# Two attention batches and eight experts on each core: tanh and its table behind the spread, gated projection ahead of the last maxima, sums first, last loads behind the broadcasts

## The chip, the cores and the metric

One Trainium2 chip, all 8 cores, each with 2 of the 16 batches and all the weights; nothing is exchanged between cores. The metric is the device time in microseconds of the slowest core. Before the change the median of three runs is 70.63 us.

## What is computed

The reference, cut to what matters:

```python
# attention: 16 heads of 8, 77 context keys, D = 128, 128 tokens per batch
q = rmsnorm((layernorm(x) @ Wq).heads) * q_gamma
k = rmsnorm((ctx @ Wkv[:, :D]).heads) * k_gamma
attn = softmax(q @ k.T / sqrt(8))
x = x + tanh(g_xattn) * ((attn @ v) @ Wproj)
# router and 8 experts, D_FF = 512, all of them computed for every token
probs = softmax(layernorm(x) @ Wg + bg);  top 2 of 8, weights divided by their sum
h = silu(x @ W1[e] + b1[e]) * (x @ W3[e] + b3[e])
out = sum over e of combine[e] * (h @ W2[e] + b2[e])
x = x + tanh(g_ffn) * out
```

The second x in the lines on router and experts is the normalised one. All is fp32.

## The kernel before

Everything is written out by hand: five engines, each with its own list of instructions in order, and semaphores between them. A wait therefore holds up all that is behind it in the same list.

**Start (lines 443 to 520, 716 to 746).** SP issues the inputs (`in_a` with x, Wq, Wkv and the context; `in_b` with the small tensors; Wproj), then 24 loads of expert weights of 256 KB each (`LOADS`, L244 to L247), of which three are in flight: each waits for the landing of the one three places before it. TensorE runs filler matmuls (`HOLD`) until the inputs are there, then the projections (`mean_w`, `wkv`, `center`, `wc`), the mean squares (`head_w`, `eps_w`), v, and a second stretch of fillers. ScalarE first loads the table of exp and tanh, takes the tanh of the two gates, loads the table of log and exp, and then takes squares, logs and exps for the norms. DVE prepares small matrices, the gated Wproj (`wpg`, `wsum`, `wmean`, `wpc`, L482 to L486), and then k and q (`kg`, `qS`, `kbd`).

**Attention (L353 to L378, L524 to L546, L752 to L850).** For each batch b and each of four groups r of heads: TensorE makes all the products with the keys (`largest`), DVE takes their maxima (L528), TensorE transposes them, ScalarE (batch 0, `max_rows`, L368) or DVE (batch 1, L536) copies them, TensorE makes the scores from `q_blk` (the queries spread by ScalarE over four blocks, `spread`, L360), subtracts the maxima (`less_max`), ScalarE takes the exponential (`prob`, L364), and TensorE makes the weighted values (`weighted`) and the sums (`summed`). DVE divides (`divide`, L542 and L545). `attended` is the output projection minus its mean, added to x minus its mean (`centered`); ScalarE squares it with a running sum (`csum`), GpSimd takes the power -0.5 (`rx`, L294), DVE scales (`normed`, L555), TensorE transposes (`turn_x2`, L795), DVE copies (`x2_copy`, L559).

**Experts (L853 to L945).** The 8 experts are cut into 16 pairs t of two blocks of the hidden dimension. Expert 0 runs in fp32. For the others the weights and the activations are split in a high and a low part (`split_hi` on ScalarE, in part on DVE at L549; `split_lo` on GpSimd, L268), and each product is three matmuls (`three`, L702 to L704). `up_gate(t)` fills two banks, ScalarE takes silu (L411), DVE multiplies (`hidden`, L638), ScalarE and DVE or GpSimd split the result (`high`, `low`, L422, L648, L307), and `down(t)` is added in a bank for each expert. TensorE runs three pairs ahead: up_gate(t+3), then down(t). Two banks take y in turn, so down of expert e waits until DVE has read expert e-2 (`weigh`, L671, then `add`, L680). At which t these stand is set by `ADDED`.

**Routing.** The router's weights `cw` are made on DVE in 11 steps between the first pairs, transposed by TensorE at t=1 (L935), copied by ScalarE (L437), written to DRAM by SP (`c_rows`, L249) and read back as 8 broadcasts over all partitions (`cbc`, L254), which `weigh` needs.

Of the kernel before, what the change touches and what calls it, by code (L numbers as in the profile page):

```python
# [8 lines left out]
NB = BATCHES // CORES  # L9
# [51 lines left out]
WARM = dict(x2=2)  # L61
HOLD = dict(start=(2 * P,) * 3, norm=(4 * P, 4 * P, 2 * P))
# [23 lines left out]
def build(nc, in_a, in_b, in_g, in_w, c_rows, out):  # L86
# [3 lines left out]
    with ExitStack() as stack:  # L90
# [65 lines left out]
        den_ps = [bank[1][:, P:2 * P], bank[5][:, 0:P]]  # L156
# [49 lines left out]
        rows_out = sem("rows_out")  # L206
# [29 lines left out]
        def _(sp):  # L236
# [3 lines left out]
            for i in range(BLK):  # L240
                sp.dma_start(wp_sb[rows(i), :], in_b[:, WP_AT:B_W].rearrange("(r i d) c -> i r d c", r=ROWG, i=BLK)[i]  # L241
                             ).then_inc(wp_in, 16)
            for n, (e, k) in enumerate(LOADS):
# [3 lines left out]
                sp.dma_start(w_raw[:, e, piece(k)], in_w[e, :, piece(k)]).then_inc(w_in[e][k], 16)  # L247
# [12 lines left out]
        def _(pool):  # L260
# [28 lines left out]
            for k in range(NCH):  # L289
                split_lo(1, k)  # L290
# [4 lines left out]
            for k in range(2):  # L295
                split_lo(2, k)
# [16 lines left out]
        def _(act):  # L313
            act.dma_start(gates[:, :], in_g).then_inc(g_in, 16)
            nc.scalar.preload_act_table_set("exp_and_others")
            act.wait_ge(g_in, 16)
            nc.scalar.activation(gates[:, :], gates[:, :], ACT.Tanh).then_inc(tanh_done, 1)
# [39 lines left out]
            def spread(b):  # L357
                act.wait_ge(qS_done, b + 1)
                for i in range(BLK):
# [80 lines left out]
        def _(dve):  # L440
# [564 lines left out]
```

## Time and profile before

| what | value |
|---|---|
| runs | 70.63, 70.63, 70.75 us |
| profiled execution | 70.7 us |
| its spans, slowest and fastest core | 69.1 (core 7) and 68.0 us (core 1) |
| TensorE busy, core 7 | 60.7 us, 88% of the span |
| VectorE (DVE) | 43.0 us, 62% |
| ScalarE (ACT) | 45.1 us, 65% |
| GpSimd (POOL) | 39.0 us, 56% |
| mean granted TensorE clock | 0.991 to 1.000 |

The span goes from the first to the last instruction of a core; the time of the execution is longer by what lies around it. An engine's busy time says little here, since each stage has its own limit: what counts is which wait ended last. In a chain of waits the work is followed back from the last instruction of a core.

### The profile page before, as it was taken

To read this page: it belongs to the slowest core of one execution; us is meant where nothing else is said; L and a number is where in the kernel's file an instruction comes from. 1 tells how busy PE (TensorE), PEld (TensorE's weight loads), DVE (VectorE), ACT (ScalarE), POOL (GpSimd) and SP (SyncE) were. 2 spreads that over 40 slices of the span, in tenths; PEclk is the share of its full clock that TensorE was granted. 3 is DMA by queue.
4 is the path that set the end of the run, shared out by engine and by line. 5 is a ranking of instruction groups with operands and counts; after the bars stand their busy time and mean duration, and the time that the engine had idled before them with its cause. 6 is when DMAs were issued, how large, how long until landed. Compare 5 with 4: busy or idle time off the path is not lost.

```text
span 69.1 us, 1986 instructions; the slowest of 8 cores (68.0 to 69.1 us)
## 1 busy us (share of the span) xinstructions
PE 60.7 (88%) x551; PEld 51.9 (75%) x551; DVE 43.0 (62%) x132; ACT 45.1 (65%) x107; POOL 39.0 (56%) x45
## 2 busy tenths in 40 slices
PE   0799997999999889999997999399999999998910
PEld 0679943246697678999986889299999999997800
DVE  2923697872534642778925767487677786789650
ACT  1648849864590576599959999919888777572000
POOL 4900064700590359967944999999989794700000
PEclk9999999999999999999999999999999999999999
DMA  0763844877878885689971602251415000000002
GB/s 0 173 121 64 284 151 146 235 200 202 204 180 197 237 199 134 159 211 266 158 286 63 160 5 87 69 112 53 142 39 125 5 0 0 0 0 9 0 0 76
DMA packets 5499, 8.21 MB, mean 119 GB/s; under 512 B 744, under 2 KB 2288, under 8 KB 5488
## 3 DMA queue, kind: packets, MB, share of 16 engines
q1 hardware_dynamic: 5344, 8.07, 44.0%
q8 instruction: 5, 0.08, 0.6%
q14 instruction: 6, 0.05, 0.2%
q10 hardware_dynamic: 144, 0.00, 0.1%
HBM read 7.93 MB, written 0.14 MB: 117 GB/s over the span
## 4 chain that ended last, share of the span: by engine, by line
DMA 53%; PE 29%; SPq 8%; DVE 3%; issue 3%; DVEq 0%
DMA w_raw<-in_w 45%; PE bank L702 10%; PE bank L704 9%; PE bank L703 9%; DMA wide<-c_rows 5%; SPq L241 4%; DMA c_rows<-cT 4%; SPq L247 2%; PE bank L707 1%; DVE early L671 1%; DVE wide L638 1%; SPq L239 1%; DVE early L663 1%; SPq L238 1%; SPq L237 1%
## 5 line engine op out<-in xcount | busy, mean ns | idle before, releaser
L268 POOL TENSOR_TENSOR w_lo<-w_raw,w_hi 128x512 fp32r<-128x512 f32 (+1 forms) x21 | 26.0, 1266 | 6.2 <-DVE w_hi L549 4.4
L702 PE MATMUL bank<-x2h,w_hi 128*128 128x256 f32 x56 | 16.1, 288 | 0.5 <-ACT wide L411 0.5
L411 ACT ACTIVATE wide<-bank,b_sb 128x256 f32<-128x256 f32 x32 | 13.4, 471 | 4.7 <-PE bank L704 4.5
L703 PE MATMUL bank<-x2h,w_lo 128*128 128x256 f32 x56 | 15.6, 279 | 0.0
L704 PE MATMUL bank<-x2l,w_hi 128*128 128x256 f32 x56 | 15.6, 279 | 0.0
L702 PEld LDWEIGHTS bank<-x2h,w_hi 128*128 128x128 f32 x56 | 10.6, 188 | 1.2 <-issue 1.2
L326 ACT CAST w_hi<-w_raw 128x512 fp32r<-128x512 f32 (+1 forms) x19 | 11.4, 612 | 0.0
L703 PEld LDWEIGHTS bank<-x2h,w_lo 128*128 128x128 f32 x56 | 10.5, 188 | 0.0
L704 PEld LDWEIGHTS bank<-x2l,w_hi 128*128 128x128 f32 x56 | 10.5, 188 | 0.0
L307 POOL TENSOR_TENSOR hl<-wide,hh 128x512 fp32r<-128x512 f32 (+1 forms) x7 | 7.9, 1141 | 3.8 <-ACT hh L422 3.8
L638 DVE SCALAR_TENSOR_TENSOR wide<-bank,b_sb,wide 128x256 f32<-128x256 f32 x18 | 7.9, 479 | 3.1 <-ACT wide L411 1.8
L702 PE MATMUL bank<-hh,w_hi 128*128 128x256 f32 x26 | 7.6, 292 | 1.4 <-DVE early L671 1.4
L638 DVE SCALAR_TENSOR_TENSOR bank<-bank,b_sb,wide 128x256 f32<-128x256 f32 x14 | 6.2, 487 | 4.1 <-PE bank L704 2.3
L704 PE MATMUL bank<-hl,w_hi 128*128 128x256 f32 x26 | 7.4, 284 | 0.0
L703 PE MATMUL bank<-hh,w_lo 128*128 128x256 f32 x26 | 7.3, 282 | 0.0
L707 PE MATMUL bank<-filler 128*128 128x256 f32 (+1 forms) x12 | 5.2, 589 | 2.2 <-DVE bias_k L458 2.2
L702 PEld LDWEIGHTS bank<-hh,w_hi 128*128 128x128 f32 x26 | 4.9, 190 | 1.9 <-issue 1.8
L364 ACT ACTIVATE wide<-bank 77x512 f32<-77x512 f32 x8 | 4.3, 591 | 2.4 <-PE bank L707 2.4
L707 PEld LDWEIGHTS bank<-filler 128*128 128x128 f32 x12 | 2.9, 259 | 3.5 <-issue 3.1
L648 DVE TENSOR_TENSOR hl<-bank,hh 128x512 fp32r<-128x512 f32 x7 | 4.8, 685 | 0.3 <-ACT hh L422 0.3
L704 PEld LDWEIGHTS bank<-hl,w_hi 128*128 128x128 f32 x26 | 4.9, 189 | 0.0
L703 PEld LDWEIGHTS bank<-hh,w_lo 128*128 128x128 f32 x26 | 4.9, 188 | 0.0
(147 smaller groups left out, 110.2 us busy)
## 6 DMA issues: line engine op xcount, KB each, us to landing
w_raw<-in_w SPq DMA_DIRECT2D x24, 256.0 KB, 3.9
wide<-c_rows SPq DMA_DIRECT2D x8, 128.0 KB, 3.1
a_sb<-in_a SPq DMA_DIRECT2D x1, 270.0 KB, 3.0
a_sb<-in_a SPq DMA_DIRECT2D x1, 128.0 KB, 3.0
out_T<-early SPq DMA_DIRECT2D x1, 128.0 KB, 1.7
b_sb<-in_b SPq DMA_DIRECT2D x1, 116.0 KB, 4.5
wp_sb<-in_b SPq DMA_DIRECT2D x4, 16.0 KB
gates<-in_g ACTq DMA_DIRECT2D x1, 1.0 KB, 3.2
```

Of the source, the lines that this page charges most:

```text
L241: sp.dma_start(wp_sb[rows(i), :], in_b[:, WP_AT:B_W].rearrange("(r i d) c -> i r d c", r=ROWG, i=BLK)[i]).then_inc(wp_in, 16)
L268: nc.gpsimd.tensor_tensor(w_lo[:, slot(e), s], w_raw[:, e, s], w_hi[:, slot(e), s].bitcast(f32), ALU.subtract).then_inc(lo_done[e], 1)
L307: nc.gpsimd.tensor_tensor(hl[:, t % HB, s], hf[:, t % FFB, s], hh[:, t % HB, s].bitcast(f32), ALU.subtract).then_inc(hl_done, units)
L326: nc.scalar.copy(w_hi[:, slot(e), s], w_raw[:, e, s]).then_inc(hi_done[e], 1)
L364: nc.scalar.activation(probs[:, b, r, :], score[b][r][0:KEYS, :], ACT.Exp).then_inc(probs_done, 1)
L411: nc.scalar.activation(hf[:, t % FFB, k * T:(k + 1) * T], up[t][:, k * T:(k + 1) * T], ACT.Silu, bias=b1[:, 2 * t + k:2 * t + k + 1]).then ...
L638: ve.scalar_tensor_tensor(out=gate[t][:, s] if on_vector(t) else hf[:, t % FFB, s], in0=gate[t][:, s], scalar=b3[:, 2 * t + k:2 * t + k + ...
L648: ve.tensor_tensor(hl[:, t % HB, :], gate[t][:, :], hh[:, t % HB, :].bitcast(f32), ALU.subtract).then_inc(low_done, 1)
L702: nc.tensor.matmul(dst, a_hi, b_hi, start=start, stop=False)
L703: nc.tensor.matmul(dst, a_lo, b_hi, start=False, stop=False)
L704: return nc.tensor.matmul(dst, a_hi, b_lo, start=False, stop=stop)
L707: return nc.tensor.matmul(dst, a, b, start=start, stop=stop, **more)
```

## The change

- SP: 21 weight loads in the first list; the three of expert 7 are issued behind the broadcasts 1, 2 and 3.
- GpSimd: `split_lo(1, k)` in the order 1, 2, 0; `split_lo(2, 0)` and `(2, 1)` each behind one `rx`.
- ScalarE: the table of exp and tanh and the tanh leave the start and go behind `spread(0)`; `spread(1)` in two halves around the first two exponentials; `split_hi(1, 0)` behind batch 0's exponentials.
- DVE: the gated projection goes from the start to a place before the last `largest` of batch 1; the reciprocals are split from the products; `normed(0)` stands before the second product; x is added to the accumulator on DVE (`add_x`, at t=5); the sixth `weigh`/`add` at t=14 instead of t=15.
- TensorE: one filler matmul less at the start, none behind `turn_x2(0)`; batch 0's sums before its weighted values; in batch 1 `attended(0)` behind the second sum; no identity matmul for x; the transposes of the routing weights inside up_gate(4) instead of behind it.

```diff
-WARM = dict(x2=2)
-HOLD = dict(start=(2 * P,) * 3, norm=(4 * P, 4 * P, 2 * P))
+HOLD = dict(start=(2 * P,) * 2, norm=(4 * P, 4 * P, 2 * P))
-LOADS = [(1, 0), (1, 1), (0, 0), (0, 1), (0, 2), (1, 2)] + [(e, k) for e in range(2, EXPERTS) for k in range(NCH)]
+LOADS = [(1, 0), (1, 1), (0, 0), (0, 1), (0, 2), (1, 2)] + [(e, k) for e in range(2, EXPERTS - 1) for k in range(NCH)]
+LAST_LOADS = (1, 2, 3)
-ADDED = (6, 7, 9, 11, 13, 15)
+ADDED = (6, 7, 9, 11, 13, 14)
-        den_ps = [bank[1][:, P:2 * P], bank[5][:, 0:P]]
+        den_ps = [bank[0][:, P:2 * P], bank[5][:, 0:P]]
...
                 sp.dma_start(cbc[:, e, :], c_rows[e:e + 1, :].to_broadcast([P, T])).then_inc(c_in[e], 16)
+                if e in LAST_LOADS:
+                    load(EXPERTS - 1, LAST_LOADS.index(e))
...
-            for k in range(NCH):
+            for k in (1, 2, 0):
                 split_lo(1, k)
...
-            for k in range(2):
-                split_lo(2, k)
+                split_lo(2, b)
...
-            nc.scalar.preload_act_table_set("exp_and_others")
-            act.wait_ge(g_in, 16)
-            nc.scalar.activation(gates[:, :], gates[:, :], ACT.Tanh).then_inc(tanh_done, 1)
             nc.scalar.preload_act_table_set("natural_log_exp_and_others")
...
             spread(0)
-            split_hi(1, 0)
-            spread(1)
+            nc.scalar.preload_act_table_set("exp_and_others")
+            act.wait_ge(g_in, 16)
+            nc.scalar.activation(gates[:, :], gates[:, :], ACT.Tanh).then_inc(tanh_done, 1)
             max_rows(0)
+            spread(1, range(2))
             prob(0, 0)
             max_rows(1)
-            for r in range(1, ROWG):
+            prob(0, 1)
+            spread(1, range(2, BLK))
+            for r in range(2, ROWG):
                 prob(0, r)
+            split_hi(1, 0)
...
-            dve.wait_ge(tanh_done, 1)
-            dve.wait_ge(wp_in, 16 * BLK)
-            ve.tensor_scalar(wpg[:, :], wp, gates[:, 0:1], None, ALU.mult).then_inc(wpg_done, 1)
-            dve.wait_ge(wpg_done, 1)
-            link(ve.tensor_reduce(wsum[:, :], wpg[:, :], AX.X, ALU.add))
-            link(ve.tensor_scalar(wmean[:, :], wsum[:, :], 1.0 / D, None, ALU.mult))
-            ve.tensor_scalar(wpc[:, :], wpg[:, :], wmean[:, 0:1], None, ALU.subtract).then_inc(wpc_done, 1)
...
-            for b in range(NB):
-                for r in range(ROWG):
-                    largest(b, r)
+            for r in range(ROWG):
+                largest(0, r)
+            for r in range(ROWG - 1):
+                largest(1, r)
+            dve.wait_ge(tanh_done, 1)
+            dve.wait_ge(wp_in, 16 * BLK)
+            ve.tensor_scalar(wpg[:, :], wp, gates[:, 0:1], None, ALU.mult).then_inc(wpg_done, 1)
+            dve.wait_ge(wpg_done, 1)
+            link(ve.tensor_reduce(wsum[:, :], wpg[:, :], AX.X, ALU.add))
+            link(ve.tensor_scalar(wmean[:, :], wsum[:, :], 1.0 / D, None, ALU.mult))
+            ve.tensor_scalar(wpc[:, :], wpg[:, :], wmean[:, 0:1], None, ALU.subtract).then_inc(wpc_done, 1)
+            largest(1, ROWG - 1)
...
-            divide(0)
-            divide(1)
+            invert(0)
+            divide(0)
+            invert(1)
             normed(0)
+            divide(1)
             x2_copy(0)
...
+            def add_x():
+                dve.wait_ge(base_full, 1)
+                ve.tensor_tensor(acc_ps, acc_ps, xT, ALU.add).then_inc(x_added, 1)
...
+                if t == ADDED[0] - 1:
+                    add_x()
...
             weighted(0, 0)
-            summed(0, 0)
...
+            for r in range(ROWG):
+                pe.wait_ge(probs_done, r + 1)
+                summed(0, r)
             for r in range(1, ROWG):
                 weighted(0, r)
-                summed(0, r)
...
+            summed(1, 0)
+            weighted(1, 0)
+            summed(1, 1)
+            centered(0)
+            attended(0)
+            summed(1, 2)
+            summed(1, 3)
+            for r in range(1, ROWG):
+                weighted(1, r)
             centered(1)
-            mm(acc_ps, ident, xT, stop=False, skip_group_check=True)
+            moved(0)
+            turn_x2(0)
             attended(1)
+            moved(1)
-            warm(WARM["x2"], SPARE)
...
-                    pe.wait_ge(lo_done[e], 2)
+                    pe.wait_ge(lo_done[e], NCH if e == 1 else 2)
                 for m, (dst, full) in enumerate(((up[t], up_full), (gate[t], gate_full))):
+                    if m == 1 and t == EP + 2:
+                        turn_weights()
```

In the new order of batch 1's sums each waits for its own exponential, and `moved(b)` is the product of the gated Wproj with batch b's attention output into the accumulator, which stood behind `attended(1)` for both batches. `turn_weights` holds the two waits and the transposes that stood at t=1 of the loop over the pairs.

## Rows read from the trace of the kernel before

**Rows 1.** Spans of the cores: us, mean granted TensorE clock

```profile
core 0: 69.0 us, clock 1.000
...
core 7: 69.1 us, clock 1.000
```

**Rows 2.** Chain of waits of core 7: start us, us, what

```profile
37.89 2.54 DMA c_rows<-cT
...
45.46 0.12 PE bank L702
```

**Rows 3.** Timeline of ACT, core 7: start us, us, what

```profile
35.75 0.36 ACT L437 COPY cT<-bank 8x256 f32<-8x256 f32 x1 [0.86 <-PE bank L935]
```

**Rows 4.** Chain of waits of core 0

```profile
2.18 9.54 PE bank L707 x36
...
17.97 4.99 PE bank L707 x132
```

**Rows 5.** Timeline of TensorE, core 0, start

```profile
2.18 2.90 PE L707 MATMUL bank<-filler 128*128 128x256 f32 x6 [2.18 <-DVE bias_k L458]
...
4.87 0.63 PE L707 MATMUL bank<-a_sb,mean_w 128*128 128x128 f32 x2
...
5.81 1.06 PE L707 MATMUL bank<-a_sb,center 128*128 128x256 f32 x2
...
7.51 0.72 PE L707 MATMUL bank<-ksq,head_w 128*128 128x154 f32 x2
```

**Rows 6.** Timeline of TensorE, core 7, start

```profile
5.77 0.60 PE L707 MATMUL bank<-a_sb,center 128*128 128x256 f32 x2
```

**Rows 7.** Tile a_sb, core 0

```profile
DMA to landing us min/median/max: 3.0/3.0/3.1
```

**Rows 8.** Timeline of DVE, core 0; in brackets the idle time before and its releaser

```profile
7.45 0.29 DVE L482 TENSOR_SCALAR wpg<-wp_sb,gates 128x128 f32<-128x128 f32 x1 [0.94 <-DMA wp_sb<-in_b]
...
8.50 0.29 DVE L486 TENSOR_SCALAR wpc<-wpg,wmean 128x128 f32<-128x128 f32 x1
...
16.98 0.48 DVE L528 TENSOR_REDUCE m_t<-bank 128x4 f32<-128x308 f32 x1 [0.89 <-PE bank L707]
...
42.66 0.88 DVE L638 SCALAR_TENSOR_TENSOR wide<-bank,b_sb,wide 128x256 f32<-128x256 f32 x2 [0.87 <-ACT wide L411]
...
61.87 0.69 DVE L648 TENSOR_TENSOR hl<-bank,hh 128x512 fp32r<-128x512 f32 x1 [0.26 <-ACT hh L422]
...
63.26 0.41 DVE L671 TENSOR_TENSOR early<-bank,wide 128x256 f32<-128x256 f32 x1
...
63.85 0.43 DVE L680 TENSOR_TENSOR bank<-bank,early 128x256 f32<-128x256 f32 x1 [0.17 <-DVE early L671]
```

**Rows 9.** Timeline of ACT, core 0

```profile
11.23 1.28 ACT L360 ACTIVATE q_blk<-qS,of_row 128x128 f32<-128x128 f32 x4 [0.69 <-DVE qS L501]
...
14.12 0.26 ACT L368 CAST mS<-bank 64x128 fp32r<-64x128 f32 x1
...
29.47 1.28 ACT L398 ACT_TABLE_LOAD   x1
...
30.77 0.84 ACT L411 ACTIVATE wide<-bank,b_sb 128x256 f32<-128x256 f32 x2
...
36.51 0.36 ACT L437 COPY cT<-bank 8x256 f32<-8x256 f32 x1 [0.86 <-PE bank L935]
```

**Rows 10.** Timeline of TensorE, core 0, later

```profile
23.07 0.49 PE L707 MATMUL bank<-wpc,oT 128*128 128x128 f32 x2
...
37.74 0.36 PE L702 MATMUL bank<-x2h,w_hi 128*128 128x256 f32 x1 [0.46 <-ACT wide L411]
...
63.93 0.36 PE L702 MATMUL bank<-hh,w_hi 128*128 128x256 f32 x1 [0.38 <-DVE early L671]
```

**Rows 11.** Timeline of GpSimd, core 0

```profile
18.85 2.57 POOL L268 TENSOR_TENSOR w_lo<-w_raw,w_hi 128x512 fp32r<-128x512 f32 x2 [4.43 <-DVE w_hi L549]
```

**Rows 12.** Busy time by stretch, core 0: PE, PEld, DVE, ACT, POOL, PEclk, DMA share, GB/s

```profile
24.00:26.00 2.00, 1.69 (x11) 1.11 (x10) 0.80 (x4) 1.24 (x5) 0.76 (x2) 1.00 0.74 220
```

More of the change, by code:

```diff
@@ L242, in _, with load @@
                              ).then_inc(wp_in, 16)
+            def load(e, k):
+                sp.dma_start(w_raw[:, e, piece(k)], in_w[e, :, piece(k)]).then_inc(w_in[e][k], 16)
             for n, (e, k) in enumerate(LOADS):
@@ L246, in _ @@
                     sp.wait_ge(w_in[ahead_e][ahead_k], 16)
-                sp.dma_start(w_raw[:, e, piece(k)], in_w[e, :, piece(k)]).then_inc(w_in[e][k], 16)
+                load(e, k)
             sp.wait_ge(cT_done, 1)
@@ L355, in _, with spread @@
             act.wait_ge(row_done, 1)
-            def spread(b):
+            def spread(b, of=range(BLK)):
                 act.wait_ge(qS_done, b + 1)
-                for i in range(BLK):
+                for i in of:
                     nc.scalar.activation(q_blk[:, b, i, :], qS[:, b, :], ACT.Copy, scale=of_row[:, i:i + 1]).then_inc(qb_done[b], 1)
@@ L530, in largest, with invert @@
                                  AX.X, ALU.max, negate=True).then_inc(max_done[b], 1)
[L532 to L534 removed]
+            for r in range(ROWG):
[10 more added lines that the diff above has]
+            largest(1, ROWG - 1)
             dve.wait_ge(mT_full, 3)
             ve.tensor_copy(mS[:, 1, :], mT_ps[1]).then_inc(mS1_done, 1)
+            def invert(b):
+                dve.wait_ge(den_full, b + 1)
+                ve.reciprocal(rden[:, b, :], den_ps[b]).then_inc(rden_done, 1)
             def divide(b):
[L539 to L542 removed]
                 dve.wait_ge(rden_done, b + 1)
@@ L707, in mm @@
                 return nc.tensor.matmul(dst, a, b, start=start, stop=stop, **more)
-            SPARE = bank[0]
-            def warm(n, into):
-                for _ in range(n):
-                    nc.tensor.matmul(into[:, 0:2 * P], filler[:, 0:P], filler[:, 0:2 * P], start=True, stop=True)
             def hold(widths, into):
@@ L779, in summed @@
                     ins = mm(den_ps[b][rows(i), :], ones[:, rows(r)], probs[:, b, r, cols(i)],
-                             start=(r == 0 and b == 1), stop=(r == ROWG - 1), skip_group_check=True)
+                             start=(r == 0), stop=(r == ROWG - 1), skip_group_check=True)
                 if r == ROWG - 1:
@@ L791, in attended, with moved @@
                 mm(c_ps[b], oT[:, b, :], wpc[:, :], start=False, skip_group_check=True).then_inc(c_full, 1)
+            def moved(b):
+                mm(acc_ps[:, cols(b)], wpg[:, :], oT[:, b, :], start=(b == 0), stop=False, skip_group_check=True)
             def turn_x2(b):
@@ L832, in _ @@
             less_max(1, range(ROWG))
+            for r in range(ROWG):
+                pe.wait_ge(probs_done, r + 1)
+                summed(0, r)
             for r in range(1, ROWG):
-                pe.wait_ge(probs_done, r + 1)
                 weighted(0, r)
-                summed(0, r)
-            for r in range(ROWG):
-                pe.wait_ge(probs_done, nth(1, r) + 1)
-                if r == ROWG - 1:
-                    centered(0)
-                summed(1, r)
+            pe.wait_ge(probs_done, nth(1, 0) + 1)
+            summed(1, 0)
+            weighted(1, 0)
+            pe.wait_ge(probs_done, nth(1, 1) + 1)
+            summed(1, 1)
+            centered(0)
+            attended(0)
+            pe.wait_ge(probs_done, nth(1, 2) + 1)
+            summed(1, 2)
+            pe.wait_ge(probs_done, nth(1, 3) + 1)
+            summed(1, 3)
+            for r in range(1, ROWG):
                 weighted(1, r)
-            attended(0)
             centered(1)
-            mm(acc_ps, ident, xT, stop=False, skip_group_check=True)
+            pe.wait_ge(wpg_done, 1)
+            moved(0)
+            turn_x2(0)
             attended(1)
-            pe.wait_ge(wpg_done, 1)
-            for b in range(NB):
-                mm(acc_ps[:, cols(b)], wpg[:, :], oT[:, b, :], start=False, stop=False, skip_group_check=True)
-            turn_x2(0)
-            warm(WARM["x2"], SPARE)
+            moved(1)
             def first(t, m, b):
@@ L874, in _, with turn_weights @@
             first(1, 1, 1)
+            def turn_weights():
+                pe.wait_ge(route_step, ROUTED)
+                pe.wait_ge(silu_done, 6)
+                for b in range(NB):
+                    ins = nc.tensor.transpose(cT_ps[:, cols(b)], cw[:, b, :], ident)
+                ins.then_inc(cT_full, 1)
             def up_gate(t):
@@ L930, in _ @@
                     up_gate(t + LAG)
-                if t == 1:
-                    pe.wait_ge(route_step, ROUTED)
-                    pe.wait_ge(silu_done, 6)
-                    for b in range(NB):
-                        ins = nc.tensor.transpose(cT_ps[:, cols(b)], cw[:, b, :], ident)
-                    ins.then_inc(cT_full, 1)
                 if t == 2:
```

8 lines of the change are left out of this document (2 added, 6 removed).

## The prediction

> **What bounds the kernel now.** I began with the spans of the cores, because the time is that of the slowest. They lie close together, 68.0 to 69.1 us, and core 7 leads core 0 by only 0.1 [rows 1]. The profiled execution took 70.7 us beside a slowest span of 69.1, so 1.6 us lie around the span. The median of the three runs shown is 70.63, and 70.63 is my base. A change under 0.2%, 0.14 us, is about what a measurement of this kernel can't tell from no change.
>
> Next the chains of waits, of two cores, since one would mislead. The page has core 7, where most of the chain is DMA: the weight loads fill the SP queue, so that `c_rows` is issued at 37.89 [rows 2], though ACT had its input ready at 36.11 [rows 3]. Core 0 copies it 0.76 later, at 36.51 [rows 9], and yet ends 0.1 earlier: its chain is a run of TensorE with short steps of the other engines [rows 4], with no DMA in it. So the queue costs core 7 what the start costs core 0. **Freeing the queue alone would leave core 0's 69.0 standing; I reckon in core 0's times.**
>
> What makes core 0 late is TensorE's clock at the start. Its first four fp32 projections still run at the rate of the lower level: the two `center` matmuls of 256 columns take 1.06 us there [rows 5] against 0.60 on core 7 [rows 6], and `head_w`, at 7.51, is still slow (0.72 for two of 154 columns). Six filler matmuls run from 2.18, and `mean_w` starts at 4.87 on core 0, behind them [rows 5], although its input had landed 3.0 us [rows 7] after an issue at about 1.1, so by about 4.1. From 2.18 TensorE's queue runs without a gap for 9.54 us, through the second filler, to the maxima at 11.7 [rows 4].
>
> **The change, part by part.**
>
> *Start.* One filler matmul less is two instructions, a third of 2.18 to 4.87, 0.9 us. The input lands at 4.1, so `mean_w` can start at 4.15: 0.72 earlier. Bounds: core 7, warm by 5.8, can keep all 0.72. Core 0 is cold until about 8.0. Work that it does 0.72 us sooner in the cold is 0.36 us of warm work, and the remaining clock rise stays where it is. I take -0.36, the row of the core that sets the end. The second filler follows in the queue and moves along. The table load and the tanh on ACT (L317, L318) and the gated projection on DVE (7.45 to 8.79 on core 0 [rows 8]) leave the start. On core 0 that gives nothing, as TensorE's run has no gap. On a core that is warm early the projection delays `kg`; there TensorE's second filler becomes the end of the start, so 0.72 stays the cap.
>
> *Table and tanh behind the spread of batch 0.* ACT's four spread copies start at 11.23 and take 1.28; then come a table load of 1.28 and a tanh of two columns, estimated at 0.2, so it is free at about 14.0. The copy of the first maxima stands at 14.12 [rows 9]. The room that the cast `split_hi(1,0)` and the spread of batch 1 had is just enough. Two spread copies (0.64) then stand where two of the four stood, the other two behind the second exponential, where ACT waits for the scores anyway. Cost 0. If the cover fails, each us of it delays the maxima by as much.
>
> The load itself: the one behind the router's exponential runs from 29.47 to 30.75 and the first silu starts at 30.77 [rows 9], so 1.28 and nothing more. The Trainium skill, ScalarE: Activation LUTs, section What ACT_TABLE_LOAD costs, adds a drain of about 1.38 us to each switch, 2.66 in all. This trace does not agree; by that rule the copy of the maxima would be late, which is a rival below.
>
> *Gated projection ahead of the last maxima.* DVE idles 0.89 us in front of the fourth `largest` of batch 1, from 16.09 to 16.98 [rows 8]. The projection is 1.34 us from 7.45 to 8.79. It ends at 17.43, and starts overlap ends a little: the fourth starts at 17.40, 0.42 late. Everything of batch 1 hangs on it (transpose of the maxima, scores, exponentials), and from there core 0's chain is 132 matmuls without a gap, 4.99 us [rows 4]. So +0.42 in full. Bounds: 0, if TensorE made it up; 1.34, if the idle time were needed for something else.
>
> *The order of sums, weighted values, `attended(0)`.* Between the transpose and the last sum of batch 1 TensorE now also does the sums of batch 0's first group and `attended(0)`, and no longer two weighted groups of batch 1. That is 8 small matmuls fewer, at 4.99 / 132 = 0.038 each 0.30 less, and `attended(0)`, 0.49 [rows 10], more: +0.19. The reciprocal of batch 1 still comes right behind the sums. `normed(0)` now stands between it and the second oT, in the time in which DVE waits for its own reciprocal: 0, with a bound of one instruction of 0.3. The identity matmul that brought x leaves TensorE where it waited for oT: 0. Batch 0's x2 comes about 0.7 us earlier, which buys nothing, because TensorE waits in order at the transpose of batch 1. GpSimd: `split_lo(1,0)` now comes behind the other two and `split_lo(2,0)` between the two `rx`; at 1.27 each [rows 11] they end before csum of batch 0 and of batch 1. 0; if one is late, at most 1.27. Middle together: 0.42 + 0.19 = **+0.61**.
>
> *Transposes of the routing weights inside `up_gate(4)`.* They stood behind its 12 matmuls and now stand behind 6 of them, which start 0.12 apart in the chain (0.12 for each piece [rows 2]), so 0.71 earlier. ACT's copy, at 36.51 with 0.86 us idle before it, and the silu(3) right behind it [rows 9] move by that 0.71; the silu that the transposes wait for lies in front of the idle time. TensorE's `up_gate(5)`, at 37.74, waited for silu(3) [rows 10]. Its idle time of 0.46 is the low bound; since a matmul's modelled end overruns the start of the next, the time lost is longer than the idle time, so I take the whole **-0.71**. Behind it ACT runs without a gap up to the first `weigh`, so down(4), which waits for that `weigh`, follows by the whole. x added on DVE (one 128x256 instruction, 0.41 for its like, `weigh`) goes into the 0.87 us before `hidden(6)` [rows 8]: 0.
>
> *Loads of expert 7 behind the broadcasts.* For core 0 nothing, as its queue was free. Core 7 gets its 0.76 of lead back, and the 0.1 by which it ended later: 0.87. New waits: broadcasts 2 to 4 stand behind a 256 KB load each; the first two have none ahead, and the third is wanted three pairs later. 0.
>
> *The sixth addition at t=14.* `weigh(5)` on DVE came behind `hidden(15)`, at 63.26, and down(14) waited for it until 63.93 [rows 8, 10]. Now weigh and add (0.41 and 0.43, with 0.17 between them [rows 8]) go before the last `low`, which had 0.26 idle before it: it ends at 63.19 instead of 62.56, and down(14), which waits for it, starts 0.24 later, at 63.43. **-0.50**. Late next is that same `low`.
>
> **Sum** on core 0: -0.36 + 0.61 - 0.71 - 0.50 = -0.96. Span 68.0. Core 7: -0.72 + 0.61 - 0.71 - 0.87 - 0.50, about 66.9, so it no longer leads. 68.0 + 1.6 = **69.6 us**, its own range 69.2 to 70.1.
>
> **The rivals.**
> (B) *The middle costs nothing and the start gives all.* If the late cores' clock rises as on core 7, and the 0.89 idle covers more: -0.72 + 0.1 - 0.71 - 0.50 gives 68.8. Against it: nothing in the change makes the rise earlier than on core 0. 15%.
> (C) *The clock rises later.* TensorE now idles 0.1 to 0.2 us between filler and `mean_w`, where core 0 was busy without a break until the rise. If the wait for the rise, 5.8 us on core 0 (2.18 to 8.0), counted from 4.15, the level would be low until 9.95; some 1.95 us more of cold work costs half, 1.0: 70.6, the same as before. For it: nothing but the new gap. 13%.
> (D) *The clock falls in the thinner stretch after the second `attended`* — the slower side. Between 24 and 26 core 0's TensorE is busy 1.69 of 2 us, and the granted clock stays 1.00 [rows 12]. The warm matmuls and the identity matmul leave this stretch, and batch 0's work moves ahead of it. If the level fell, it would stay low for 3.6 us (core 7's rise at 5.8) to 5.8 (core 0), at half the price: +1.8 to +2.9, so 71.4 to 72.5. It decides once TensorE stands still long enough in front of the second x2 transpose; I expect about 1.5 us. 8%. The Trainium skill, TensorE: Matmul & The Clock Gate, section Part 1: The HAM clock gate, says that the gate goes back to 1.2 GHz when the engine has been idle.
> (E) *The table switch drains ACT.* 1.38 us more there puts the copy of the maxima at 15.4, the fourth `largest` at 18.26 instead of 17.40: +0.86, 70.5. Against it the load at 29.47. 8%.
> That the change doesn't do what it says (the queue freed to no use) is true for core 0 and already in the sum.
>
> **How the numbers follow.** The forecast has 50%, B 15, C 13, D 8, E 8; 6 are left for what I don't see, split evenly. Faster by over 0.14 us: 50 + 15, most of E, 3 of C and 3: 77%. The same: 7 of C and 2 of E: 9%. Slower: D, 3 of C and 3: 14%. The range for 8 in 10 goes from the good end, 68.9, to C, 70.7; D and the tip of B are left out.
>
> **What would show it.** Core 0-like cores: `mean_w` at about 4.15; the maxima of batch 0 at 11.4. No gap behind the table load; the fourth `largest` directly behind the projection, about 1.34 after the projection starts. cT copied 0.7 us closer to the third silu and no wait in `up_gate(5)`. No DMA in the chain of any core. down(14) directly behind down(13). It is wrong if the second x2 transpose comes much earlier or later relative to the maxima of batch 0 than today plus 0.61, or if 128-column matmuls after it run at twice their time.

## The result, and the profile after

The changed kernel is slower: 71.68 us as the median of four runs (71.36 to 75.58) beside 70.69 for the kernel before (70.63 to 70.81); the ratio is 1.0109, with a 95% interval of 1.0071 to 1.0147: 1.1% slower. The ratio compares only runs in which neither die as a whole is slower than the other at a lower clock. The run of 75.58 us is not among them; its core 5 took 73.7 us at a mean clock of 0.904. A fifth run, 71.70 us, stands outside the median and is in the counts below. The forecast was 69.6 us with a range of 68.9 to 70.7, and it is missed on the other side.

The profiled execution took 71.36 us. First the spans of the cores, with the mean granted clock (answering to [rows 1]):

```profile
core 0: 67.5 us, clock 1.000
core 1: 69.4 us, clock 0.971
core 2: 69.4 us, clock 0.967
core 3: 69.5 us, clock 0.968
core 4: 68.2 us, clock 1.000
core 5: 69.3 us, clock 0.967
core 6: 69.5 us, clock 0.969
core 7: 69.1 us, clock 1.000
```

Two things are new: five cores have a mean clock of 0.97, and core 7 is at 69.1 with its clock at 1.00. Where the five lose their clock is seen in the stretches of one microsecond (columns as in [rows 12]), here of core 3:

```profile
16.00:17.00 1.00, 0.63 (x13) 0.32 (x11) 0.73 (x3) 1.00 (x4) 0.00 (x0) 1.00 0.75 223
17.00:18.00 1.00, 1.00 (x5) 0.45 (x9) 0.60 (x3) 0.88 (x2) 0.00 (x0) 0.62 0.75 90
18.00:19.00 1.00, 1.00 (x12) 0.27 (x4) 0.36 (x2) 0.00 (x0) 0.84 (x1) 0.50 0.74 258
19.00:20.00 1.00, 1.00 (x28) 0.86 (x24) 0.00 (x0) 0.20 (x1) 1.00 (x2) 0.50 0.62 213
20.00:21.00 1.00, 1.00 (x32) 0.95 (x28) 0.00 (x0) 1.00 (x3) 1.00 (x2) 0.67 0.72 174
```

From 17.2 to 20.7 us the granted clock is 0.50, the lower of the two levels (1.2 of 2.4 GHz). The microsecond ahead of it has TensorE busy for only 0.63: it stands still in front of the transpose of batch 1's maxima. In the chain of waits of core 3 that stretch reads

```profile
15.91 0.17 DVE wmean L539
16.23 0.14 issue
16.37 0.48 DVE m_t L526
16.85 0.14 issue
16.99 0.30 PE bank L838
17.29 8.28 PE bank L721 x156
```

and on core 0, where the clock held, in its own chain

```profile
16.77 0.30 PE bank L838
17.07 6.67 PE bank L721 x156
```

The same 156 matmuls take 8.28 us on the one and 6.67 on the other. **The fall costs 1.6 us**, and on both cores the chain goes through the moved projection (`wmean`) and the fourth maxima `m_t` just ahead. TensorE on core 0, timeline:

```profile
16.77 0.30 PE L838 MATMUL bank<-ident_sb,m_t 128*128 128x128 f32 x1 [0.37 <-DVE m_t L526]
```

0.37 us of idle time, on each of the eight cores (0.37 or 0.38). In the kernel before no such wait is listed on any core; its row on core 0:

```profile
17.64 0.33 PE L829 MATMUL bank<-ident_sb,m_t 128*128 128x128 f32 x1
```

Where the projection now stands, and what became of ScalarE (core 0, timelines of DVE and of ACT, the latter answering to [rows 9]):

```profile
14.91 0.28 DVE L536 TENSOR_SCALAR wpg<-wp_sb,gates 128x128 f32<-128x128 f32 x1
...
15.95 0.29 DVE L540 TENSOR_SCALAR wpc<-wpg,wmean 128x128 f32<-128x128 f32 x1
16.15 0.47 DVE L526 TENSOR_REDUCE m_t<-bank 128x4 f32<-128x308 f32 x1
```

```profile
11.43 1.28 ACT L372 ACT_TABLE_LOAD   x1
12.72 0.20 ACT L374 ACTIVATE gates<-gates 128x2 f32<-128x2 f32 x1
13.02 0.26 ACT L369 CAST mS<-bank 64x128 fp32r<-64x128 f32 x1
```

**Who loses the clock** goes with when it had risen at the start. TensorE on core 3, which loses it, and then on core 7, which keeps it (answering to [rows 5]):

```profile
6.00 1.06 PE L721 MATMUL bank<-a_sb,wc 128*128 128x128 f32 x4
6.86 0.50 PE L721 MATMUL bank<-ksq,head_w 128*128 128x154 f32 x2
```

```profile
4.59 0.76 PE L721 MATMUL bank<-a_sb,mean_w 128*128 128x128 f32 x2 [0.36 <-DMA a_sb<-in_a]
...
7.36 0.72 PE L721 MATMUL bank<-ksq,head_w 128*128 128x154 f32 x2
7.88 0.64 PE L721 MATMUL bank<-early,eps_w 128*128 128x128 f32 x2
...
18.05 0.30 PE L838 MATMUL bank<-ident_sb,m_t 128*128 128x128 f32 x1 [0.37 <-DVE m_t L526]
```

Core 3 turns fast within `ksq,head_w`, at about 7.0; core 7 is still slow in `early,eps_w` at 7.9; core 0 turned within `center`, at about 6. The other five cores of this run fit: core 4 turned at about 8 and keeps its clock, cores 1, 2, 5 and 6 turned between about 6.5 and 7.4 and lose it. So the two ends keep their clock behind the pause, the middle loses it. The borders are not the same in every kernel: in the second kernel of section 4, core 7 turned at about 7.9 and still lost it.

### The profile page after: what moved, and what is told of

Its sections match the earlier page's. It is cut to its first block, busy times and chain, and to the rows that moved or that the text cites. A ratio compares the mean times of both kernels' runs of the same rounds, so it can differ in the third digit from the quotient of the medians.

```text
span 69.5 us, 1974 instructions; the slowest of 8 cores (67.5 to 69.5 us)
## 1 busy us (share of the span) xinstructions
PE 61.5 (89%) x545; PEld 52.4 (75%) x545; DVE 42.8 (62%) x133; ACT 45.3 (65%) x107; POOL 39.0 (56%) x45
## 4 chain that ended last, share of the span: by engine, by line
PE 84%; DVE 6%; issue 4%; POOL 1%; ACT 0%; DVEq 0%; ACTq 0%; POOLq 0%
PE bank L721 39%; PE bank L716 15%; PE bank L718 14%; PE bank L717 14%; DVE m_t L526 2%; POOL rx L299 1%; PE bank L805 1%; DVE filler L459 1%; DVE early L671 1%; DVE xn L559 1%; PE bank L838 0%; DVE wsum L538 0%; ACT csq L388 0%; PE bank L759 0%; DVE early L666 0%
## 5 line engine op out<-in xcount | busy, mean ns | idle before, releaser
L716 PE MATMUL bank<-x2h,w_hi 128*128 128x256 f32 x56 | 16.2, 290 | 0.0
L721 PE MATMUL bank<-filler 128*128 128x256 f32 (+1 forms) x10 | 4.4, 580 | 2.2 <-DVE bias_k L464 2.2
L721 PEld LDWEIGHTS bank<-filler 128*128 128x128 f32 x10 | 2.2, 244 | 3.3 <-issue 3.1
```

What stands on the lines that cost most here:

```text
L716: nc.tensor.matmul(dst, a_hi, b_hi, start=start, stop=False)
L721: return nc.tensor.matmul(dst, a, b, start=start, stop=stop, **more)
```

## The experiments

"Median" is that of 4 to 18 runs of a kernel. Kernels told of together ran in turn on one chip, and the kernel before with them; the changed kernel itself ran in none of these rounds, so its counts come from other rounds than all the others. "Fell" counts, over the cores of all runs of a kernel, those with a mean granted clock of 0.955 to 0.98, which is what one fall of some 3.5 us leaves of 1.00. The changed kernel has 20 of 40.

**1. Fillers into the pause.**

```diff
             pe.wait_ge(probs_done, 2)
+            for _ in range(4):
+                nc.tensor.matmul(bank[0][:, 2 * P:4 * P], filler[:, 0:P], filler[:, 0:2 * P], start=True, stop=True)
             pe.wait_ge(max_done[1], ROWG)
```

The theory (1): the pause lets the clock fall. Its rival is told along with it:

> The changed kernel with four more filler matmuls of 256 columns on TensorE, in the pause in front of the transpose of batch 1's maxima. Theory 1 (the pause, filled by nothing while DVE runs the gated projection, makes the clock fall at 17 us): no core shows a granted clock of 0.5 between 17 and 21, every core's span is at most 68.3, time 69.5 to 70.0. Theory 2 (it is the whole stretch of small matmuls before it that is too thin, whatever stands in the pause): some cores still fall, spans of 69.3 to 69.9 stay, time 71.4 or more. Theory 3 (the fall is not what costs): no change of the time whether the clock falls or not.

Measured: 73.79 us, and yet no core fell, 0 of 32. In place of the fall, 14 of 32 cores had a mean clock of 0.90. Spans and clocks of its cores, then stretches of core 3:

```profile
core 1: 67.8 us, clock 1.000
core 2: 71.8 us, clock 0.900
core 3: 72.4 us, clock 0.898
core 4: 71.9 us, clock 0.897
core 5: 71.9 us, clock 0.898
core 6: 68.3 us, clock 1.000
```

```profile
18.00:19.00 1.00, 1.00 (x15) 0.43 (x13) 0.64 (x3) 0.74 (x2) 0.00 (x0) 1.00 0.77 193
32.00:33.00 1.00, 1.00 (x11) 1.00 (x11) 0.90 (x4) 1.00 (x3) 0.25 (x1) 1.00 0.07 27
33.00:36.00 3.00, 3.00 (x21) 2.84 (x20) 2.64 (x12) 3.00 (x8) 3.00 (x3) 0.82 0.00 0
36.00:40.00 4.00, 4.00 (x28) 3.79 (x27) 1.65 (x5) 3.34 (x10) 2.20 (x4) 0.81 0.02 6
```

The clock is 1.00 through the stretch where it fell, so with fillers in the pause the fall is gone. But a granted clock of 0.81 comes in the dense experts, from 33 us on: a second limit, which neither theory had. It is taken up in 5.

**2. The projection elsewhere on DVE.** The seven lines go behind the casts of `w_hi`, in front of `invert(0)`.

> The changed kernel with the gated projection behind the two casts of expert 1's weights, so that the fourth maxima come as soon as their matmuls are done. Theory 1 (the pause of 0.4 us and more does it): transpose of batch 1's maxima 0.4 us earlier relative to the first maxima, and the clock holds on all or nearly all cores; 69.2 to 69.7. Theory 2 (the missing sums in front of the transpose do it): the maxima come 0.4 earlier but cores still fall; 71.0.

74.13 us, worse. In front of `attended(0)` TensorE now waits 0.97 us for `oT` (core 4). Cores 1, 2, 4 and 6 lose the clock behind that, at 22 to 25 us, three of them for some 10 us; 17 of 40 cores have a mean clock of 0.92 or 0.93. Cores 3 and 7 still lose it at 17, although no wait is listed in front of the transpose any more, as theory 2 had it. The first place is not the only one where it can fall; a pause elsewhere in this thin part of the kernel can do it too.

**3. The first sums of batch 0 back in front of the transpose.** They go back into their old bank too, for which batch 0's reciprocal waits for one more result.

```diff
             weighted(0, 0)
+            summed(0, 0)
             pe.wait_ge(probs_done, 2)
```

> The changed kernel with batch 0's first group of sums back in front of the transpose (in the bank where it was before). Theory 2: the clock holds on all cores, 69.8 to 70.1. Theory 1 (the pause, which is 0.2 us shorter here but still there): fewer cores fall, or as many; 71.0 to 71.7.

72.37 us, ratio 1.023 (1.018 to 1.028); 9 of 32 cores fell. Six more, all in one run of 74.67 us, had a mean clock of 0.89 or 0.90, as in 1 but without any fillers. The eight matmuls shorten the idle time from 0.37 to 0.15 us, and the falls don't go away; with other rounds and so few cores, 9 of 32 beside 20 of 40 doesn't show that they become fewer. That all cores would stay at 1.00 is refuted.

**4. One part alone, or one part back.** Five kernels; the late parts alone ran on the chip of 1 to 3, the other four on a second one.

The projection alone moved, everything else as before:

> The kernel before with one part alone: the four vector operations of the gated projection go from in front of the queries' scaling to between the third and the fourth maxima of batch 1; the tanh, the tables, the three start fillers, the first sums in front of the transpose and everything late stay as before. Theory 1 (the pause that the projection opens on TensorE in front of the transpose of batch 1's maxima, about 0.6 us, is what lets the clock fall): a granted clock of 0.50 from about 17 us on at least two cores, those cores' spans 1 us or more above the others', median 70.9 to 71.8 us (no gain late, the start perhaps slightly longer idle at the fillers). Theory 2 (it takes the shorter start, two fillers, together with the pause): 1.00 on all cores, and 70.6 to 71.2 us. The sum of the prediction by itself (no clock change): start -1.08 on the vector engine hidden by the fillers up to 0.4, middle +0.4: 70.5 to 71.1 us.

The changed kernel with the third filler at the start (`start=(2 * P,) * 3`):

> The changed kernel with the third filler of the start put back. Theory 1 (only the pause in front of the transpose of batch 1's maxima matters for the clock): 0.50 on several cores from about 17 us as in the changed kernel, and 71.6 to 72.1 us (0 to 0.4 us later). Rival (the shorter, thinner start puts the clock at the edge, so that the pause tips it): 1.00 everywhere between 15 and 25 us, and 69.6 to 70.2 us.

The changed kernel with projection, tanh and filler back at the start:

> The changed kernel with one part undone: the tanh with its table and the four operations of the gated projection back at the start, three start fillers; the order of the sums, the shortened waits of the experts, x on the vector engine and the late parts stay. Theory 1 (the pause made by the projection): no pause in front of the transpose of batch 1's maxima beyond 0.3 us, 1.00 on all cores from 14 to 25 us, and 69.0 to 69.9 us (70.7 less 0.69 and 0.62, the measured late terms, and between 0.2 more and 0.3 less for the order of sums and attended). Theory 2 (the missing first sums in front of the transpose are enough): the clock falls to 0.50 on some cores at about 17 us, and 71 us or more.

The late parts alone, in the kernel before (transposes inside `up_gate(4)`, the last loads, the sixth addition):

> The kernel before with only the late parts of the change: loads of expert 7 behind the broadcasts, transposes of the routing weights inside up_gate(4), sixth addition at t=14. My sum for these: -0.71 and -0.50, so 69.4 to 69.6, the clock at 1.00 on all cores between 17 and 21. A rival says that the late parts gain less because the early cores' gain is all the queue: 70.2 or more.

The late parts and two fillers at the start:

> The kernel before with the late parts alone (loads of the last expert behind the broadcasts, transposes of the routing weights inside an expert's first halves, sixth addition a step earlier) and two fillers at the start instead of three. The forecast's term for the shorter start was -0.36 us with the projection gone from the vector engine; here the projection stays there, so that the fillers may not be what is waited for. Theory 1 (the start is set by the fillers on TensorE): 69.4 to 69.7 us, clock 1.00. Rival (the start is set by the chain of the vector engine, or the clock rises later): 69.8 to 70.6 us.

| kernel | idle in front of the transpose, us | fell | median, us |
|---|---|---|---|
| before (32 runs, two chips) | none listed | 5 of 256 | 70.71 to 70.86 |
| late parts | none listed | 1 of 32 | 69.83 |
| late parts, two start fillers | none listed | 2 of 32 | 69.92 |
| changed, projection at the start | about 0.1 | 8 of 32 | 71.69 |
| changed, first sums back | 0.15 | 9 of 32 | 72.37 |
| projection moved, alone | 0.15 | 13 of 40 | 72.42 |
| changed, three start fillers | 0.37 | 17 of 40 | 72.14 |
| changed | 0.37 | 20 of 40 | 71.68 |
| changed, four fillers in the pause (1 and 5) | filled | 0 of 184 | see 5 |

A row of the one with the projection alone (TensorE, core 7, which fell):

```profile
17.63 0.30 PE L830 MATMUL bank<-ident_sb,m_t 128*128 128x128 f32 x1 [0.16 <-DVE m_t L520]
```

The late parts bring 0.88 us (69.83 against 70.71 in the same rounds), where the forecast's terms for them were 0.71 and 0.50; section 6 has the rest. The moved projection alone makes the kernel 2.2% slower (1.022, 1.016 to 1.029). The time that I had given it, up to 71.8, was too little. It ran in the same rounds as the kernel before, where 0 of 56 fell, so the moved projection is enough for the fall. The third start filler, the rival of the second kernel, changes nothing in the falls. The kernel with the projection at the start bears out its theory 2: the idle time was small, as theory 1 said, but 8 of 32 cores fell, and the time of 71.69 us is that of the changed kernel. Core 1 of it:

```profile
17.00:18.00 1.00, 0.89 (x9) 0.49 (x9) 0.45 (x3) 1.00 (x3) 0.00 (x0) 0.74 0.89 305
```

**So each of two steps alone makes cores fall: the moved projection, and the new order of the middle without it,** in which the first sums are missing in front of the transpose. By the table more cores fall with a longer pause, but 8 of 32 and 20 of 40 from different rounds are weak evidence for that. With a chance near one in two on each of eight cores, nearly every run has one fallen core, and the slowest core is the time. And the pause isn't even needed. In the kernel with the late parts and two start fillers, core 3:

```profile
15.00:16.00 1.00, 1.00 (x11) 0.35 (x7) 0.59 (x2) 0.95 (x3) 0.00 (x0) 1.00 0.78 266
16.00:17.00 1.00, 1.00 (x24) 0.76 (x21) 0.48 (x1) 0.11 (x2) 0.00 (x0) 1.00 0.55 121
17.00:18.00 1.00, 1.00 (x13) 0.40 (x9) 0.42 (x2) 1.00 (x2) 0.00 (x0) 0.78 0.83 279
18.00:19.00 1.00, 1.00 (x12) 0.29 (x4) 0.54 (x2) 0.06 (x1) 0.65 (x1) 0.50 0.94 295
```

TensorE counts as busy for the whole of each microsecond, and still the clock falls, at about 17.5. What is ahead are mostly matmuls on 32 of the 128 rows (`kbd,qS`, `q_blk,kn`, `mS,pick`). The kernel before stands close to the edge there, if its own few falls are the same (none of them was profiled).

**5. Fillers again, and the 0.81.** Three kernels on the second chip of 4, then the kernel of 1, the first of these three and a new one together on another.

> The changed kernel with four filler matmuls in the pause in front of the transpose of batch 1's maxima and with the third filler of the start put back. The pause as cause of the fall to 0.50: no core falls at 17 us, as with the fillers alone. What is open is the granted clock of 0.81 from about 32 us on 2 to 4 cores, which the fillers alone had in each of their runs. Theory a (it needs the shorter start, by which more cores come into the expert stretch at once at the full clock): no 0.81, spans 67.5 to 68.8 us, and 69.6 to 70.3 us. Theory b (the fillers, or the unbroken full clock ahead of the experts, bring it, whatever the start): 0.81 on 2 to 4 cores, 73.2 to 74.2 us.

> The changed kernel with the gated projection, the tanh and the third filler back at the start, and two filler matmuls in front of the transpose of batch 1's maxima, where 0.1 to 0.15 us of pause are left without the first sums of batch 0. If the pause there is what brings the fall to 0.50 on 8 of 32 core runs of the same kernel without these fillers, none falls, and the time is 69.4 to 70.0 us (0.2 us of fillers less 1.8 us of a fallen core). If a thin stretch as a whole brings it, whatever the pause, one or two cores still fall in most runs, 71.2 to 71.8 us. 0.81 late (if the fillers bring it): 73 us or more.

> The kernel before with the late parts and two filler matmuls in front of the transpose of batch 1's maxima, where it has no pause. If the fillers are only a cost here: 69.8 to 70.1 us (69.83 of the late parts alone, up to 0.2 more), and no core below a mean clock of 0.98. If fillers ahead of the middle bring the granted clock of 0.81 from 32 us on: 73 us or more, with two or more cores below 0.91.

> The same kernel as the changed one with four fillers and two fillers at the start (73.79 us with 0.81 late on 2 to 4 cores in each of 4 runs), now on the same chip and in the same rounds as the one with three fillers at the start, which had no 0.81 in 11 runs, but on another chip. If the shorter start brings the 0.81: again 73 us or more here, and 70.2 to 70.7 us for the other. If it was the other chip that made the difference: both alike, either both 69.3 to 70.7 us or both above 73 us.

> The same kernel as the changed one with four fillers and the third start filler back (70.47 us before, on one chip), beside the one with two. If the start decides: 70.2 to 70.7 us, no 0.81. If the chip decides: as its neighbour.

> The kernel before with the late parts, two fillers at the start and two in front of the transpose of batch 1's maxima: the shorter start and the fillers without the moved projection and the new order of the middle. If the shorter start together with fillers is enough for the 0.81: two or more cores below a mean clock of 0.91, 73 us or more. If it needs the new middle as well, or the other chip: 69.5 to 70.0 us, no core below 0.98.

| kernel | median, us | fell | below 0.955 |
|---|---|---|---|
| changed, 4 fillers, 3 at the start | 70.47 | 0 of 88 | 0 |
| changed, projection at the start, 2 fillers | 70.25 | 0 of 80 | 0 |
| late parts, 2 fillers | 70.05 | 0 of 32 | 0 |
| changed, 4 fillers (as 1), other chip | 70.42 | 0 of 32 | 0 |
| changed, 4 fillers, 3 at the start, other chip | 70.61 | 0 of 32 | 0 |
| late parts, 2 start fillers, 2 fillers, other chip | 69.89 | 0 of 32 | 0 |

The sharpest pair is the second row against the fourth of the table in 4, two filler matmuls apart on the same chip, in other rounds: 70.25 against 71.69 us, 0 of 80 against 8 of 32 fallen. The rounds don't explain it, as the kernel before fell on 0 of 56 cores in the earlier ones and on 5 of 144 in the later. So what TensorE has to do in front of that transpose decides on the fall. The fillers end the idle time and also put matmuls on all 128 rows into the thin stretch; no kernel does one without the other, so which of the two counts is not shown.

The 0.81 stays open. The first row seemed to say that it needs the shorter start; the fourth row is the kernel of 1, and on its chip there is none. So the shorter start and the fillers don't bring it by themselves, and the chip or its state has a part in it. Whether the shorter start is needed as well was not tested, since the kernel with the longer one never ran on the chip of 1. Fillers may not be needed at all: the one run of the kernel of 3 with six cores at a mean clock of 0.89 or 0.90 was on that chip. (On the last chip the kernel before had four cores at a mean clock of 0.94 to 0.96 in each of its seven runs, 72.03 us, so no ratio is given there; by the count of 4 that is 24 of 56 fallen and 6 lower, and what they are is open, as no trace of it was kept. How often the kernel before loses its clock thus depends on the chip as well.)

**6. The end of the span.** On cores that hold the clock the changed kernel should have been faster still. From the start of the last vector operation to the end of the span lie 2.57 to 2.86 us on the eight cores before, 3.03 to 3.27 after, and the profile after has a last packet on a queue for instructions (here core 0, 67 to 68 us, the only one there; the other seven cores have one too, and before has none behind its output):

```profile
DMA packets 1, 0.01 MB, mean 8 GB/s; under 512 B 0, under 2 KB 0, under 8 KB 0
## 3 DMA queue, kind: packets, MB, share of 16 engines
q14 instruction: 1, 0.01, 3.5%
```

The three moved loads have lost the waits that stood in front of them, so SyncE's program is three instructions shorter. Putting them back:

```diff
                 if e in LAST_LOADS:
+                    sp.wait_ge(w_in[EXPERTS - 2][LAST_LOADS.index(e)], 16)
                     load(EXPERTS - 1, LAST_LOADS.index(e))
```

> The kernel before with the late parts, and in front of each of the three loads of the last expert behind the broadcasts a wait of SyncE for the same piece of the expert before it, which has landed long since; so SyncE's program has as many waits as in the kernel before. In all kernels with the late parts the profile has a fetch of instructions (queue q14) behind the landing of the output, and 3.0 to 3.3 us from the start of the last vector operation to the end of the span, where the kernel before has no such fetch there and 2.6 to 2.9 us. Theory 1 (SyncE's program, shorter by three waits, ends so that its last piece is fetched only at the end): no fetch behind the output, 2.6 to 2.9 us at the end, and 69.2 to 69.5 us. Rival (another engine's program, or the place of the fetch is not SyncE's): fetch and 3.0 us or more stay, 69.6 to 70.0 us.

> The kernel before with two of the three late parts: transposes of the routing weights inside an expert's first halves, and the sixth addition a step earlier; the loads of the last expert stay in the first loop of loads. Theory 1 (the end fetch is SyncE's and comes with the moved loads): no fetch behind the output, 2.6 to 2.9 us at the end. The cores whose experts wait for the broadcasts (late queue) may be up to 0.7 us longer than in the kernel with the moved loads, others 0.4 to 0.5 us shorter: 69.3 to 70.0 us. Rival (the fetch comes with one of the two parts that are kept): 3.0 us or more at the end, 69.7 to 70.4 us.

> The kernel before with the late parts, two fillers at the start, two fillers in front of the transpose of batch 1's maxima, and SyncE's three waits: the version that the runs point to. Without the waits it took 69.89 us. If the end fetch goes: 69.2 to 69.6 us, no core below 0.98. If not: 69.7 to 70.1 us.

With the waits there are 2.55 to 2.65 us at the end of all eight cores, and no fetch behind the output; with the loads left in their first place 2.62 to 2.83 and none either. In the kernel before and in these two, the last fetch of every core comes between 52 and 59 us instead. The end of core 0 in the kernel with the waits (timeline), and two of that kernel's spans:

```profile
64.85 0.48 DVE L670 TENSOR_TENSOR early<-early 128x128 f32<-128x128 f32 x2
65.43 0.34 SPq L263 DMA_DIRECT2D out_T<-early  x1
```

```profile
core 0: 67.4 us, clock 1.000
...
core 4: 67.9 us, clock 0.998
```

67.4 less 64.85 is 2.55. What is shown is that **three waits more or fewer in SyncE's program decide on some 0.5 us at the end of every core.** That it is the length of the program, as theory 1 has it, is argued. Of the gain only a part is to be seen in the time: 69.84 us as a median of six, four of them from 69.46 to 70.02 and two at 71.0 and 71.1 with one core at 69.5. One of those two is a fall (0.975), the other has a clock of 1.00 and isn't explained. Its ratio is 0.978 (0.971 to 0.986), to a kernel before that took 71.42 us on this chip; the late parts without the waits have 0.984 (0.980 to 0.987), to 70.71 us on another. That overlaps, so the two can't be told apart by time. With the loads back the runs are 70.09, 70.20, 70.32 and one of 79.99 (one core at a mean clock of 0.85). Their median without the last, 70.20, beside 69.59 of the four quiet runs with the waits makes the moved loads worth some 0.6 us, from three and four runs; the end fetch takes most of that away again.

The third, meant to be the best of all, took 74.78. In four of its six runs one core stood at 73.1 to 73.4 us with a mean clock of 0.92 to 0.93, a loss that its profiled run (69.71 us, all cores at 0.99 or more) doesn't show. Its neighbour without the waits had none in four runs on another chip; the kernel before had one such run in eleven on this one (75.65 us, one core at 0.931). The cause stays open. The best version is therefore the late parts alone, with or without the waits: 1.6 to 2.2% faster than the kernel before.

## Why the prediction was wrong, point by point

**The step that failed** is the middle, +0.61: the gated projection ahead of the last maxima, "+0.42 in full", and with it the order of the sums, +0.19. Both were priced by the delay in the chain, and what TensorE does meanwhile was put at nothing. It stands still in front of the transpose, with the sums that had been its work there moved behind, in a stretch of narrow matmuls. That costs 1.6 us through the clock on three to five of the eight cores in each run, and either half of the step alone is enough for falls (13 of 40 cores with only the projection moved, 8 of 32 with the new order and the projection back at the start).

The vector side holds: the idle time that the projection was to use is there, it goes from 14.91 to about 16.2, and the fourth `largest` stands right behind it. Rival D had the mechanism and a time, 71.4 to 72.5, that holds the measured 71.68, but by luck: it put the fall at 24 to 28 us, where TensorE does wait 1.09 us for the second x2, at a price of 1.8 to 2.9 us, and gave it 8%. At 24 to 28 us no core of the changed kernel lost its clock in the profiled run. I had looked for the longest pause rather than for a pause behind thin work.

The other terms, on two cores of the changed kernel against core 0 of before (each from the start of the row that ends the part):

| term | forecast | core 7, clock kept | core 3, clock lost |
|---|---|---|---|
| start (a run of four maxima: 12.64 before; 12.82, 11.76) | -0.36 | +0.18 | -0.88 |
| middle (transpose of the second x2: 26.95; 27.54, 28.09) | +0.61 | +0.41 | +2.02 |
| transposes, loads (down(4): 44.76; 44.92, 45.20) | -0.71 | -0.43 | -0.70 |
| sixth addition (last vector operation: 66.40; 65.94, 66.23) | -0.50 | -0.62 | -0.61 |
| the end (span less that) | 0 | +0.56 | +0.67 |
| span against 69.0 | -0.96 | +0.1 | +0.5 |

*Start.* The filler that was taken out did let `mean_w` start at 4.08 on core 3, near the forecast 4.15. But of the cores that keep their clock, the one that ends last is one whose clock rises late, and core 7 is such a core: its input landed late too (0.36 us of waiting), and its clock rose at about 8. On such a core nothing is gained. For core 7 itself the forecast had 66.9, from a rise at 5.8; it took 69.1. That late rise is rival C in small, and I had spread the gain over all cores.

*Table and tanh.* Right: 1.28 us of load, tanh at 12.72, the copy at 13.02 without a wait, so rival E is rejected. The Trainium skill, ScalarE: Activation LUTs, section What ACT_TABLE_LOAD costs, adds a drain to the load; this trace does not agree, with 0.01 us between the end of the load and the tanh.

*Middle.* Without the clock +0.41 where +0.61 was given. On core 7 the transpose of batch 1's maxima stands 5.23 us behind the start of the first maxima (18.05 less 12.82), against 5.00 before (17.64 less 12.64): the projection moved it by 0.23, not by 0.42, as in the kernel before TensorE was still busy with the sums up to 17.64. Behind it the order of the sums and `attended(0)` cost 0.18 of the 0.19 given.

*Transposes of the routing weights.* -0.70 on core 3 and -0.69 on core 0 (43.37 less 26.25, against 44.76 less 26.95), as forecast. On core 7 `weigh` waited for the broadcast, which took 5.01 us in the chain (3.62 before), so the sign "No DMA in the chain of any core" failed there. That is worth 0.3. The forecast had the broadcasts at no cost; that the moved loads lengthen them is not shown, since with the loads back in their first place (6) core 2 had broadcasts of up to 5.4 us too.

*Sixth addition.* -0.62 and -0.61 for a forecast of -0.50.

*The end.* It was no part of the sum. The 0.56 and 0.67 us there take away all of the gain of the sixth addition.

So even with the clock kept everywhere the forecast was too good: the changed kernel with fillers in the pause takes 70.42 to 70.61 us, not 69.6. Against the late parts alone (69.83, on another chip) the moved projection, the new order and the fillers together cost some 0.6.

## What to carry to other kernels

When a step is moved so that TensorE waits for it, price the pause by the work around it as well: in a stretch of matmuls on 32 rows a pause of 0.15 us made a quarter to a third of the cores lose half their clock for some 3.5 us, and in a kernel where 8 of 32 fell, two filler matmuls there brought the rate to 0 of 80. On eight cores the time follows the unluckiest one, so count such falls over all cores of all runs, not in the one that the page shows. And look at what lies behind the last operation: an engine's program that changes its length by three instructions can move the end by 0.5 us.

## What the runs showed of the hardware

- The lower level came with TensorE counted busy 1.00 in each microsecond ahead (the late parts with two start fillers, core 3 at about 17.5). In the changed kernel's profiled run it came on the five cores whose clock had risen between about 6.5 and 7.4 us, and not on the three with 6 or 8.
- A third granted clock, 0.81, appeared from 33 us on in the kernel with fillers on one chip, on cores 2, 3, 4 and 5 of the profiled run, at 71.8 to 72.4 us beside 67.1 to 68.7 on the others. The Trainium skill, TensorE: Matmul & The Clock Gate, section Part 1: The HAM clock gate, tells of such a limit of 13/16 for a whole die once three of its cores run dense matmuls. The level agrees with 0.81 in the profiled run. The place agrees in two of the four runs, where cores 4 to 7 had a mean clock of 0.90 and the other die 1.00. It doesn't in the other two: in the profiled run it was two cores of each die, in the last one only cores 6 and 7. The same kernel on another chip had none.
- A fetch of instructions behind the landing of the output, with some 0.5 us at the end of the span (3.0 to 3.3 against 2.55 to 2.65), came and went with three waits of SyncE.
